# A transformer block on one core: attention ordered by batch instead of by head group

## The edit

Attention runs batch by batch: 32 units, 8 for each batch, unrolled. The next batch's projections, the layernorm of the one after, and the output projection of the one before go one at a time through bank 7 as tasks between the units (`TASKS`). A unit's maxima and exponentials stand ahead of the bank's task in the order of VectorE and ScalarE. The high and low parts of queries and keys are written to DRAM and read back as strips of 64 rows, so that one product replaces two of 32 rows. The mask is added in PSUM by a product with the identity; the maxima are plain reductions, and the exponentials read PSUM. The weights of the first shared expert are split inside the last units, and only the last batch's output projection stands in the shared stage. The three loops over `U` below are those of TensorE, ScalarE and VectorE, in this order.

```diff
+            def spill(qk, b, m):
+                sp.wait_ge(s_clo, 4 * b + 2 * qk + m + 1)
+                dram = (q_dram, k_dram)[qk][b, m]
+                for at, part in enumerate((c_hi[qk], c_lo[qk], c_hi[qk])[0:2 + qk]):
+                    sp.dma_start(dram[:, at, :, :], part[:, m, :].bitcast(fp32)).then_inc(s_spill[2 * b + m], 16)
+            def strips(b, m):
+                half = 2 * b + m
+                sp.wait_ge(s_spill[half], 16 * 5)
+                if half >= HR:
+                    sp.wait_ge(s_s, QP * (half - HR + 1))
+                for i in range(2):
+                    for part in range(2):
+                        at = slice(2 * STR * i + STR * part, 2 * STR * i + STR * part + STR)
+                        sp.dma_start(st[0][at, half % HR, :, :],
+                                     q_dram[b, m].rearrange("(a i) u d n -> i (u d) a n", i=2)[i]).then_inc(s_strip[half], 16)
+                        sp.dma_start(st[1][at, half % HR, :, :],
+                                     k_dram[b, m].rearrange("(a i) u d n -> i (u d) a n", i=2)[i, D * part:D * part + STR]
+                                     ).then_inc(s_strip[half], 16)
...
+        FIRST_BANKS, TASK_BANK = (5, 4), 7
+        TASKS = {U: (kind, U // NP + step) for U in range(UNITS)
+                 for slot, kind, step, first, end in ((0, "q", 1, 0, B - 1), (1, "k", 1, 0, B - 1), (2, "ln", 2, 0, 1),
+                                                      (2, "oc", -1, 1, B), (3, "v", 1, 0, B - 1), (4, "ln", 3, 0, 1),
+                                                      (4, "po", -1, 1, B), (7, "ch", -1, 1, B))
+                 if U % NP == slot and first <= U // NP < end}
...
-            def scores(g, u):
...
-                for qt in range(TB):
-                    keys = (qt + 1) * P
-                    for part in range(2):
-                        for r in (2 * pair, 2 * pair + 1):
-                            strip = slice(STR * r, STR * r + STR)
-                            last = pe.matmul(ps[:, r, QK[qt]:QK[qt] + keys],
...
+            def scores(U):
+                b, p = divmod(U, NP)
+                half, a = divmod(U, QP)
+                if a == 0:
+                    pe.wait_ge(s_strip[half], 16 * 8)
+                if U >= 2:
+                    pe.wait_ge(s_exp, U - 1)
+                for i in range(2):
+                    pe.matmul(ps[:, 2 * (U % 2) + i, 0:3 * P], ident_r[:, :], mask_r[:, :], start=True, stop=False, skip_group_check=True)
                 for qt in range(TB):
                     keys = (qt + 1) * P
+                    for i in range(2):
+                        strip = slice(2 * STR * i, 2 * STR * i + 2 * STR)
+                        last = pe.matmul(ps[:, 2 * (U % 2) + i, QK[qt]:QK[qt] + keys],
+                                         st[0][strip, half % HR, a, qt * P:(qt + 1) * P].bitcast(f32r),
+                                         st[1][strip, half % HR, a, 0:keys].bitcast(f32r),
+                                         start=False, stop=True, skip_group_check=True)
                 last.then_inc(s_s, 1)
...
+            def bank_free(kind, b):
+                before_task = {("q", 1): (s_gstep, 3), ("q", 2): (s_hful, 4 * KC), ("q", 3): (s_h2l, 1), ("ln", 2): (s_clo, 8),
+                               ("ln", 3): (s_v, 2), ("v", 1): (s_hful, 3 * KC)}.get((kind, b))
+                if before_task is None:
+                    before_task = {"k": (s_clo, 4 * b + 2), "oc": (s_clo, 4 * (b + 3)) if b < B - 2 else (s_h2l, b),
+                                   "v": (s_otl, b - 1), "po": (s_v, b + 3) if b < B - 2 else (s_otl, b + 1),
+                                   "ch": (s_yg, b + 1)}[kind]
+                pe.wait_ge(*before_task)
...
+            for U in range(UNITS):
+                if U + 3 < UNITS:
+                    scores(U + 3)
+                if U % 2 == 0 and U > 0:
+                    values_back(U // 2 - 1)
+                if U + 1 < UNITS:
+                    transposes(U + 1)
+                if U % 2:
+                    values(U // 2)
+                if U in TASKS:
+                    task(*TASKS[U])
...
                 gate_up(u)
+                if u == 0:
+                    pe.wait_ge(s_h2l, B - 1)
+                    attention_to_channels(pe, B - 1)
+                if u == 1:
+                    project_out(pe, B - 1)
                 if u == LATER:
-                    tokens_to_channels(pe, 2)
+                    tokens_to_channels(pe, B - 1)
...
+            def exps(U):
+                act.wait_ge(s_nm, U + 1)
                 for qt in range(TB):
                     for i in range(2):
                         o = QB[qt] + i * (qt + 1) * P
-                        w = p_sb[:, u % SR, o:o + (qt + 1) * P]
-                        last = act.activation(w, w, ACT.Exp, scale=SCALE,
-                                              bias=nmax[:, u % SR, 2 * qt + i:2 * qt + i + 1])
+                        last = act.activation(p_sb[:, U % SR, o:o + (qt + 1) * P],
+                                              ps[:, 2 * (U % 2) + i, QK[qt]:QK[qt] + (qt + 1) * P], ACT.Exp,
+                                              bias=nmax[:, U % MR, 2 * qt + i:2 * qt + i + 1])
...
+            for U in range(UNITS):
+                if U + 2 < UNITS:
+                    exps(U + 2)
+                if U - 1 in TASKS:
+                    task_high(*TASKS[U - 1])
+                if U + 1 < UNITS:
+                    weights_out(U + 1)
+                if U % 2:
+                    values_out(U // 2)
+                if U == UNITS - 7:
+                    act.wait_ge(s_ws[0], 16)
+                if 0 <= U - (UNITS - 7) < IT:
+                    shared_high(U - (UNITS - 7))
+            task_high(*TASKS[UNITS - 1])
...
-            def masked(g, u):
...
-                        last = dve.tensor_tensor_reduce(p_sb[:, u % SR, QB[qt] + i * w:QB[qt] + (i + 1) * w],
-                                                        ps[:, 2 * pair + i, QK[qt]:QK[qt] + w],
-                                                        mask[:, qt * P:qt * P + w], 1.0, FLOOR, ALU.add, ALU.max,
-                                                        rmax[:, u % SR, j:j + 1])
-                last.then_inc(s_ttr, 1)
-                dve.wait_ge(s_ttr, g * UN + u + 1)
-                dve.tensor_scalar(nmax[:, u % SR, :], rmax[:, u % SR, :], -SCALE, None, ALU.mult).then_inc(s_nm, 1)
+            def largest_scores(U):
+                dve.wait_ge(s_s, U + 1)
                 for qt in range(TB):
+                    last = dve.tensor_reduce(nmax[:, U % MR, 2 * qt:2 * qt + 2],
+                                             ps[:, 2 * (U % 2):2 * (U % 2) + 2, QK[qt]:QK[qt] + (qt + 1) * P], AX.X, ALU.max,
+                                             negate=True)
+                last.then_inc(s_nm, 1)
...
+            for U in range(UNITS):
+                kind, b = TASKS.get(U - 1, ("", 0))
+                if U + 3 < UNITS:
+                    largest_scores(U + 3)
+                task_low(kind, b)
+                if U % 2 == 0 and U > 0:
+                    normalise(U // 2 - 1)
+                if U + 1 < UNITS:
+                    weights_out(U + 1)
+                if kind == "ln":
+                    ln_low(dve, b)
+                if kind == "po":
+                    residual(b)
+                if TASKS.get(U - 2, ("", 0))[0] == "po":
+                    modulated(TASKS[U - 2][1])
+                if 0 <= U - (UNITS - 6) < IT:
+                    shared_low(dve, U - (UNITS - 6))
...
-            attention_low(2)
-            modulated(0)
-            attention_low(3)
-            modulated(1)
-            channels_low(dve, 0)
-            shared_low(dve, 0)
-            channels_low(dve, 1)
-            shared_low(dve, 1)
```

More of the change, by code:

```diff
@@ L36 @@
 SHARED_AT = (E - 1, E - 3)
-UN = 2 * B
+NP = H // 2
+UNITS = B * NP
+HALVES = 2 * B
+STRIP = 2 * GH
+QP = NP // 2
 HD = D + 1
-VS = (H - 1) * HD + P
+VS = 288
 STR = P // GH
-FLOOR = -3.0e38
 EXP_MAX = 87.0
+SPARE = 728
+GAP = 1110
 def adaln_block_kernel(nc, x, c_t, wmod, wqk, bqk, low_rows, wv, bv, wo, bo, wr, experts, shared, out):
@@ L140, in adaln_block_kernel @@
         a1 = ExitStack()
+        wc_hi = sb("wc_hi", [P, 2, KC, C], f32r, where=a1)
+        wc_lo = sb("wc_lo", [P, 2, KC, C], f32r, where=a1)
+        wv_raw = sb("wv_raw", [P, KC, C], where=a1)
+        wv_hi = sb("wv_hi", [P, KC, C], f32r, where=a1)
+        wv_lo = sb("wv_lo", [P, KC, C], f32r, where=a1)
+        xn = sb("xn", [P, NT, C], where=a1)
+        h_full = sb("h_full", [P, 2, KC, N], where=a1)
+        wr_sb = sb("wr_sb", [P, KC, P], where=a1)
+        mod_sb = sb("mod_sb", [P, 2, KC, B], where=a1)
@@ L142, in adaln_block_kernel @@
+        ct_sb = sb("ct_sb", [P, KC, B], where=a1)
+        sc_sb = sb("sc_sb", [P, KC, B], where=a1)
+        bqk_sb = sb("bqk_sb", [P, 2, 2], where=a1)
+        bqk_all = sb("bqk_all", [P, 3 * G], where=a1)
```

(222 more changed lines are left out.)

352 lines of the change are left out of this document (106 added, 246 removed).

## The program it belongs to

```python
mod = (silu(c) @ wmod).reshape(4, 6, 1, -1)
sa, ca, ga, sb, cb, gb = (mod[:, i] for i in range(6))
ga, gb = (sign(g) * max(abs(g), 0.25) for g in (ga, gb))
h = layernorm(x) * (1 + ca) + sa
q, k, v = (heads(h @ W.T + b) for W, b in ...)          # 16 heads of 16 channels
attn = softmax(where(causal, q @ k.T * 16 ** -0.5, -1e9))
x = x + ga * ((attn @ v) @ Wo.T + bo)
h = layernorm(x) * (1 + cb) + sb
# 8 experts of 640 hidden channels, the two largest per token; 2 shared experts for all tokens
x = x + gb * (sum_top2(weight * expert(h)) + shared_0(h) + shared_1(h))
```

## The kernel as it stood

| | before |
|---|---|
| median of 3 runs | 434.9 us |
| lowest and highest | 428.3 and 437.19 us |
| profiled execution, its own time | 430.11 us |
| profiled execution, span | 428.3 us |
| PE busy | 375.1 us (88%) |
| DVE busy | 304.5 us (71%) |
| ACT busy | 236.0 us (55%) |
| POOL busy | 110.8 us (26%) |

### One profiled run, no edit

The page is one execution under the profiler, slowest core; times in us unless marked ns, Lnnn a source line. Parts: engine busy times, 40 slices in busy tenths (PEclk is TensorE's granted clock), DMA queues, the critical chain, the costliest instruction groups (busy, mean ns, idle before and its releaser), DMA issues.

```text
span 428.3 us, 8587 instructions
## 1 busy us (share of the span) xinstructions
PE 375.1 (88%) x2808; PEld 323.1 (75%) x2808; DVE 304.5 (71%) x865; ACT 236.0 (55%) x516; POOL 110.8 (26%) x124
## 2 busy tenths in 40 slices
PE   4597888998888679999989998999999999999950
PEld 4484655665566468788868888999999999999950
DVE  4958568757777697727794267788888888888830
ACT  1345468757678363355413346666666666666720
POOL 5321251000000002000026606143434343433332
PEclk9999789989899989999989999999999999999995
DMA  8410620560000196298216234442423232323262
GB/s 238 192 51 1 171 79 2 169 227 2 0 2 2 16 385 252 59 428 334 99 32 253 101 41 84 79 62 49 65 49 70 49 66 44 73 41 73 33 148 25
DMA packets 21993, 44.39 MB, mean 104 GB/s; under 512 B 5340, under 2 KB 17884, under 8 KB 20672
## 3 DMA queue, kind: packets, MB, share of 16 engines
q1 hardware_dynamic: 14720, 32.22, 21.8%
q0 software_dynamic: 6832, 11.33, 14.2%
q10 hardware_dynamic: 416, 0.53, 0.3%
HBM read 33.48 MB, written 11.63 MB: 105 GB/s over the span
## 4 chain that ended last, share of the span: by engine, by line
PE 63%; DVE 20%; issue 6%; ACT 6%; POOL 1%; DMA 1%; ACTq 1%; DVEq 0%; POOLq 0%
PE ps L630 54%; DVE p_sb L1293 4%; PE ps L799 3%; PE ps L813 2%; DVE w_lo L1608 2%; ACT w_hi L1190 2%; DVE p_t L1303 2%; DMA wmod_first<-in_wmod 1%; ACT q_sub L1049 1%; DVE act_lo L1554 1%; DVE act_f L1540 1%; PE ps L922 1%; PE ps L786 1%; POOL acc L556 1%; DVE w_lo L1532 1%
## 5 line engine op out<-in xcount | busy, mean ns | idle before, releaser
L1608 DVE TENSOR_TENSOR w_lo<-w_raw,w_hi 128x768 fp32r<-128x768 f32 x72 | 69.0, 958 | 10.8 <-ACT w_hi L1190 8.1
L556 POOL DMA_INDIRECT acc<-y_out,of_slot x23 | 36.7, 1595 | 92.9 <-DVE y_out L1621 90.5
L1190 ACT ACTIVATE w_hi<-w_raw 128x768 fp32r x72 | 60.3, 837 | 0.0
L1058 ACT ACTIVATE p_sb<-p_sb,nmax 128x256 f32<-128x256 f32 (+1 forms) x128 | 47.5, 443 | 6.4 <-DVE nmax L1299 6.2
L1188 ACT ACTIVATE r_f<-ps 128x256 f32<-128x256 f32 (+1 forms) x75 | 25.1, 334 | 46.9 <-PE ps L630 44.7
L630 PE MATMUL ps<-xt_hi,w_hi 128*128 128x256 f32 x160 | 47.6, 297 | 1.6 <-DVE xt_lo L1520 0.9
L630 PE MATMUL ps<-xt_hi,w_lo 128*128 128x256 f32 x160 | 45.2, 283 | 0.0
L630 PE MATMUL ps<-xt_lo,w_hi 128*128 128x256 f32 x160 | 45.2, 282 | 0.0
L799 PE MATMUL ps<-ident,p_sb 128*128 128x128 f32 x192 | 29.5, 294 | 14.3 <-DVE p_t L1303 12.2
L1293 DVE CUSTOM_DVE_ANT_0 p_sb<-ps,mask 128x256 f32<-128x256 f32 (+1 forms) x128 | 37.9, 352 | 2.2 <-PE ps L786 0.9
L630 PE MATMUL ps<-xt_lo_odd,w_hi 128*128 128x128 f32 x140 | 38.6, 275 | 0.0
(11 more groups left out here) (246 smaller groups left out, 1010.5 us busy)
## 6 DMA issues: line engine op xcount, KB each, us to landing
w_raw<-in_experts SPq DMA_DIRECT2D x8, 1920.0 KB, 11.8
w_raw<-in_shared SPq DMA_DIRECT2D x2, 1920.0 KB, 9.3
slots_x<-zeros SPq DMA_DIRECT2D x8, 260.0 KB, 3.1
xg<-slots_x SPq DMA_DIRECT2D x8, 256.0 KB, 2.9
x_all<-in_x SPq DMA_DIRECT2D x4, 256.0 KB, 4.4
wmod_rest<-in_wmod SPq DMA_DIRECT2D x1, 1024.0 KB, 8.0
acc<-x_all SPq DMA_DIRECT2D x4, 256.0 KB, 12.2
acc<-y_shared POOLq DMA_DIRECT2D x1, 1024.0 KB
```

The lines of the kernel that those rows point to most:

```text
L556: pool.indirect_dma_start(acc[:, :], bass.IndirectOffsetOnAxis(ap=of_slot[:, block, AT_TOKEN - C:AT_TOKEN - C + 1].bitcast(i32), axis=0), ...
L1058: last = act.activation(w, w, ACT.Exp, scale=SCALE, bias=nmax[:, u % SR, 2 * qt + i:2 * qt + i + 1])
L1190: act.activation(w_hi[:, tile, :], next_weights(2, eid, tile), ACT.Copy).then_inc(s_wh, 1)
L1608: dve.tensor_tensor(w_lo[:, tile, :], next_weights(2, eid, tile), w_hi[:, tile, :].bitcast(fp32), ALU.subtract).then_inc(s_wlo, 1)
```

## On the chip

The changed kernel takes 442.3 us (median of 4 runs, 441.6 to 442.9), the kernel before 432.5 us (median of 4, the three above and the profiled one). The changed kernel is slower. The profiled execution took 441.6 us, with a span of 439.8 us.

What follows compares the result with a forecast made beforehand. The prediction took the attention stage to be bound by TensorE and the handing of tiles between engines. With units unchanged, 4 us at the start plus 10.5 us at the end gave about 14 us gained: 420 us, 405 to 436.

Steps and rivals of the forecast that it cites:

- The start: Before the first units: one batch projected instead of four, so transposes starting at 43.8 us start near 40; 4 us gained.
- The units: In the attention units: VectorE's gain and the waits on the tasks' single bank cancel, leaving 3.4 us a unit.
- The end: From last value products to first shared product: 11.5 us shrink to about 1; added and removed shared-stage work about equal.
- The case against: In the units: single-bank waits and DRAM passes cost 0.7 us each, losing 22 us, about 443 us; chance of slower 0.13.

## Afterwards

### Why the prediction was wrong

I predicted 420 us: a gain of 4 us at the start and 10.5 us at the end, with units of unchanged pace, off the 434.9 us known then. Measured were 442.3 us, against 432.5 us before; the ratio of 1.0305 compares them with 429.2 us, so a loss of 13 us stands in place of a gain of 14 us.

**Main cause.** Queries and keys go through DRAM, and that takes 11.2 to 13.4 us from VectorE's last low part to the landing of the strips (the rows that the scores' products read). In the change it begins in the second unit of the batch before, for scores that TensorE reaches four turns of its loop later (a turn per unit); that leaves it 8.6 to 9.1 us. At the head of each batch TensorE therefore waits, 10.0 us the first time and 4.9, 2.1 and 3.6 us later, and as its program has them in this order, the transposes and value products behind the scores wait with it. With the way through DRAM taken out of the scores' waits, all transfers left in and the attention working on zeros, the kernel took 421.7 us, 20.6 us less than the changed kernel.

**The start: 4 us gained, I said, with transposes near 40 us.** This step failed. I named the way through DRAM, but priced it by a single load of 128 KB, 2.1 us. The measured way of the first batch is a sequence of four parts: 2.0 us until the last awaited write is issued, 4.3 us until it lands, 3.2 us until the last of eight reads is issued, 3.4 us until it lands, 13.0 us in all. TensorE waited 10.0 us of them. The first scores came 4.3 us later than before, not earlier, and the transposes in front of the first value products at 50.8 us.

**The units: gain on VectorE and waits at the bank cancel, 3.4 us a unit.** This step failed too, by what it left out. I had the same way through DRAM nowhere in this term, as if it were hidden behind the units, and did not compare its length with the distance from the projection to the scores. The units took 132.5 us, not 116.3 us. With the strips of batches 1 to 3 read from data written earlier they took 117.6 us, which is 3.7 us a unit (3.6 us before) and 1.3 us in all more than before. So the gain on VectorE and the waits at the bank did nearly cancel, as forecast: in that run TensorE's waits for VectorE's copies of the weights were 6.8 us, 12.2 us before, and its waits in front of tasks 7.3 us, 1.9 us before. The other 14.9 of the 16.2 us are the way through DRAM. Of these 10.6 us are direct waits. At least part of the rest is a lower clock behind them: between 60 and 80 us the granted clock was 0.67 of full speed, a mean over the two levels of 1.2 and 2.4 GHz, and 1.00 in the run without the waits; six transposes that took 0.88 us at 50.8 us took 1.54 us at 72.2 us, behind the second wait. The Trainium skill, "TensorE: Matmul & The Clock Gate", section "What's actually happening", says that the array is throttled by default and that activity releases it; the trace agrees, 0.67 with the waits and 1.00 without.

**The end: 10.5 us gained, nothing lost in the shared stage.** This held, but for 1 us: from the end of the last value products to the first shared product 1.4 us in place of 10.8 us, so 9.3 us gained, and from there to the end 270.6 us in place of 270.3 us.

**The case against.** I had written that 0.7 us lost in every unit, by the bank and the DRAM passes, would give 443 us. The time came out there, but by luck: the units lost 0.5 us each and the start 4.3 us, and not in every unit but at the head of each batch. The DRAM passes were the cause, and the bank was not: with its tasks put first on ScalarE and VectorE, TensorE's waits in front of them fell from 8.0 to 0.6 us, and the kernel still took 439.4 us; with the strips' waits gone, 7.3 us of waits in front of tasks stayed, and the kernel took 428.0 us. What the bank's waits are worth beside that stays open.

**The proof by mending.** With batch 1's projections ahead of the first unit and those of batches 2 and 3 three units earlier, nothing left out, the kernel took 422.8 us, a ratio of 0.980 (0.971 to 0.990) to the kernel before, and TensorE waited for no strips but the first batch's (5.7 us). So the order by batch does bring a gain, some 8.5 us of the 14 us forecast; the place for the projections took it away.

### What to carry to other kernels

A way through DRAM has a length: add up issue of the writes, landing, issue of the reads, landing, and set the sum against the time between the producer and the first consumer. Here the sum was 11.2 to 13.4 us and that time 8.6 to 9.1 us. If the way is longer, start it earlier: the same bytes, asked for seven turns ahead instead of four, left no wait in the units. The Trainium skill, "DMA: Bandwidth & Descriptors", section "Rules for kernel authors", says to issue a DMA early and to wait for it late; the run with the projections ahead agrees, 442.3 to 422.8 us.

### What the runs showed of the hardware

Issuing the reads was a fourth of the way: each strip read of 128 KB held the queue of SyncE for 0.33 to 0.44 us, so the last of eight was issued 3.2 to 3.4 us behind the landing of the writes, and it landed 3.2 to 5.6 us after its issue. The awaited writes landed 3.1 to 6.0 us after theirs; what makes this differ was not tested. The Trainium skill, "DMA: Bandwidth & Descriptors", section "Issuing engines are not separate DMA queues", calls the time that a sequencer needs to start a DMA usually small beside the DMA itself; in these traces one issue of 0.43 us is small beside its landing, but the issues in a row, 3.2 to 3.4 us, are not.

Here the waits of TensorE cost more than their length. Removing 10.6 us of waits for strips in the middle of the units shortened these by 14.9 us, with a granted clock between 60 and 80 us of 1.00 in place of 0.67.
